# A two-layer gated cross-attention and expert kernel: the Front's calls in another order, and the shared expert split four and four around the routed experts

### What does this kernel compute?

```python
x = x + tanh(g_xattn[0]) * L0_xattn(layernorm(x), ctx)   # one head; query half and pooled context half
x = x + tanh(g_ffn[0])   * L0_ffn(layernorm(x))          # shared expert + 3 of 15 routed experts + residual
x = x + tanh(g_xattn[1]) * L1_xattn(layernorm(x), ctx)   # 8 heads, strided head mask
x = x + tanh(g_ffn[1])   * L1_ffn(layernorm(x))          # 2 of 8 experts, chosen per sequence by its first token

# L0_ffn
shared  = gelu(x @ sW1 + sb1) @ sW2 + sb2                # 128 -> 512 -> 128, every token
weights = softmax(x @ gW + gb); topv, topi = top_k(weights, 3)
routed  = sum over the 3 chosen e of topv * (gelu(x @ rW1[e] + rb1[e]) @ rW2[e] + rb2[e])   # 128 -> 256 -> 128
return shared + routed + x

# L1_ffn
_, idx = top_k(x[:, 0, :] @ Wr + br, 2)
return mean over the 2 chosen of (gelu(x @ W1[idx] + b1[idx]) @ W2[idx] + b2[idx])
```

### What does the change do?

The lists of calls of the Front and of layer 1 are put into another fixed order on ScalarE, VectorE and TensorE. The shared expert does four groups ahead of the routed experts and leaves four to the last block. There its loop is taken apart into single calls (late_hidden, late_outputs, late_back, late_gelu, late_copy, late_split, late_add), which stand among layer 1's calls in the three lists and use layer 1's PSUM banks; they write their own scratch in the room of the expert weights. combine(u) of the last four units waits for the unit's late add, layer 1's first transpose_rows waits for all late adds, and the first hidden and outputs calls wait for the late calls on their banks. A scratch of the places table moves from uT to hc, so that uT is kept. The core of the diff:

```diff
-        moved = uTf[:, 0:NT * K0 * (E0 - 1)].rearrange("p (c e) -> p c e", e=E0 - 1)
+        moved = hcf[:, 0:NT * K0 * (E0 - 1)].rearrange("p (c e) -> p c e", e=E0 - 1)
...
-        EARLY = NQ - 2
+        EARLY = NQ - 4
...
-                save_probabilities(1)
-                high_half(15)
-                similarity_exp(2)
-                high_half(16)
-                normalise_first(4)
...
-                save_tokens(5)
+                high_half(15)
+                save_tokens(7)
+                gate_exp(0)
+                high_half(16)
                 save_probabilities(3)
-                gate_exp(0)
...
+                choose(3)
+                add_normalised(2)
+                add_normalised(3)
+                count(2)
                 hat_weights(5)
-                gate(2)
                 add_attention(4)
+                place(3)
                 second_scales(4)
                 product(6)
                 hat_weights(6)
-                gate(3)
+                count(3)
                 split_low(4)
                 add_attention(5)
                 second_scales(5)
+                gate(2)
+                choose(4)
+                split_low(5)
+                place(4)
                 add_normalised(4)
+                hat_weights(7)
+                gate(3)
                 product(7)
-                hat_weights(7)
-                add_normalised(5)
-                split_low(5)
+                count(4)
                 add_attention(6)
+                choose(5)
                 second_scales(6)
-                choose(4)
-                count(4)
+                place(5)
+                add_attention(7)
                 split_low(6)
                 gate(4)
-                place(4)
-                add_attention(7)
...
             m_st, m_one = sem("m1_stored"), sem("m1_one")
+            l_h, l_hf, l_lo, l_y, l_yc, l_t, l_x = (sem("late_" + s) for s in (
+                "h_psum", "gelu", "split", "y_psum", "y_copied", "t_psum", "x"))
+            late_hf = [spare[:, 3072 + 512 * k:3584 + 512 * k] for k in range(2)]
+            late_yT = [spare[:, 4096 + QTOK * k:4096 + QTOK * (k + 1)] for k in range(2)]
+            late_hid = hcf.bitcast(F16).rearrange("p (g h c t) -> p g h c t", g=2, h=2, c=4)
+            LATE_LAST = 4 * (NQ - EARLY) - 1
+
+            def late_chunk(g, c):
...
-                for c in range(4):
-                    shared_hidden(EARLY, c, pe)
-                shared_outputs(EARLY, 0, pe, late_mix, first=True)
-                shared_outputs(EARLY + 1, 1, pe, late_mix, last=True)
-                shared_back(EARLY + 1, 1, pe, late_mix)
+                def late_hidden(g, c):
+                    q, cs, o = late_chunk(g, c), slice(c * P, (c + 1) * P), HB[c % 2][:]
+                    ug, ul = (uT[:, h, g * QTOK:(g + 1) * QTOK] for h in range(2))
+                    after(pe, l_hf, q - 2)
+                    mm(o, S1[:, 0, cs], ug, start=True, stop=False)
+                    mm(o, S1[:, 1, cs], ug, start=False, stop=False)
+                    mm(o, S1[:, 0, cs], ul, start=False, stop=True).then_inc(l_h, 1)
+
+                def late_outputs(g, c):
+                    k, cs = g % 2, slice(c * P, (c + 1) * P)
+                    if c == 0:
+                        after(pe, l_yc, g - 1 - EARLY)
+                        mm(YB[:], b2a[:], GT[:, g * QTOK:(g + 1) * QTOK], start=True, stop=False)
+                    after(pe, l_lo, late_chunk(g, c))
+                    mm(YB[:], S2[:, 0, cs], late_hid[:, k, 0, c, :], start=False, stop=False)
+                    mm(YB[:], S2[:, 1, cs], late_hid[:, k, 0, c, :], start=False, stop=False)
+                    ins = mm(YB[:], S2[:, 0, cs], late_hid[:, k, 1, c, :], start=False, stop=(c == 3))
+                    if c == 3:
+                        ins.then_inc(l_y, 1)
+
+                def late_back(g):
+                    after(pe, l_yc, g - EARLY)
+                    after(pe, l_x, g - 1 - EARLY)
+                    for j in range(TQ):
+                        ins = nc.tensor.transpose(TU[:, j * P:(j + 1) * P], late_yT[g % 2][:, j * P:(j + 1) * P], ident)
+                    ins.then_inc(l_t, 1)
 
                 def transpose_tokens(u):
...
                 def transpose_rows(u):
+                    if u == 0:
+                        after(pe, l_x, NQ - 1 - EARLY)
...
                 def hidden(b):
+                    if b < 2:
+                        after(pe, l_hf, LATE_LAST)
...
                 def outputs(b):
+                    if b == 0:
+                        after(pe, l_yc, NQ - 1 - EARLY)
...
+                late_hidden(4, 0)
+                late_hidden(4, 1)
+                late_hidden(4, 2)
+                late_outputs(4, 0)
+                late_outputs(4, 1)
+                late_hidden(4, 3)
+                late_outputs(4, 2)
+                late_hidden(5, 0)
+                late_hidden(5, 1)
+                late_hidden(5, 2)
+                late_hidden(5, 3)
+                late_outputs(4, 3)
+                late_hidden(6, 0)
+                late_back(4)
+                late_outputs(5, 0)
+                late_outputs(5, 1)
+                late_hidden(6, 1)
+                late_outputs(5, 2)
+                late_hidden(6, 2)
+                late_outputs(5, 3)
+                late_hidden(6, 3)
+                late_hidden(7, 0)
                 transpose_tokens(0)
+                late_hidden(7, 1)
                 scores(0)
+                late_outputs(6, 0)
+                late_hidden(7, 2)
+                late_outputs(6, 1)
+                late_outputs(6, 2)
+                late_back(5)
+                late_outputs(6, 3)
+                late_hidden(7, 3)
                 transpose_probabilities(0)
+                late_outputs(7, 0)
                 attention_output(0)
                 transpose_tokens(1)
+                late_back(6)
+                late_outputs(7, 1)
+                late_outputs(7, 2)
+                late_outputs(7, 3)
...
             def _(act):
-                for g in range(EARLY, NQ):
-                    for c in range(4):
-                        shared_gelu(g, c, act, late_mix)
-                shared_copy(EARLY, 0, act, late_mix)
-                shared_copy(EARLY + 1, 1, act, late_mix)
+                def late_gelu(g, c):
...
+                    q = late_chunk(g, c)
+                    after(act, l_h, q)
+                    after(act, l_lo, q - 2)
+                    nc.scalar.activation(late_hf[c % 2], HB[c % 2][:], ACT.Gelu, bias=cols[:, V_SB1 + c:V_SB1 + c + 1], scale=UN1
+                                         ).then_inc(l_hf, 1)
+
+                def late_copy(g):
+                    after(act, l_y, g - EARLY)
+                    after(act, l_t, g - 2 - EARLY)
+                    nc.scalar.copy(late_yT[g % 2], YB[:]).then_inc(l_yc, 1)
 
...
+                late_gelu(4, 0)
+                late_gelu(4, 1)
+                late_gelu(4, 2)
+                late_gelu(4, 3)
+                late_gelu(5, 0)
+                late_gelu(5, 1)
+                late_gelu(5, 2)
+                late_gelu(5, 3)
+                late_copy(4)
+                late_gelu(6, 0)
+                late_gelu(6, 1)
+                late_gelu(6, 2)
                 normalise(0)
+                late_gelu(6, 3)
                 stage_tokens(0)
+                late_copy(5)
+                late_gelu(7, 0)
                 exponentials(0)
+                late_gelu(7, 1)
+                late_gelu(7, 2)
+                late_copy(6)
                 stage_probabilities(0)
                 normalise(1)
+                late_gelu(7, 3)
                 stage_tokens(1)
+                normalise(2)
+                late_copy(7)
                 second_normalise(0)
+                exponentials(1)
+                stage_tokens(2)
                 stage_rows(0)
...
                 nc.vector.memset(bias_one, 1.0 / SW).then_inc(m_one, 1)
-                s_link = Chain(dve, s_lk)
-                for g in range(EARLY, NQ):
-                    shared_split(g, g % 2, dve, s_link, late_mix)
-                for g in range(EARLY, NQ):
-                    shared_add(g, g % 2, dve)
...
 
+                def late_split(g, c):
+                    k = g % 2
+                    after(dve, l_hf, late_chunk(g, c))
+                    after(dve, l_y, g - 2 - EARLY)
+                    link(nc.vector.tensor_scalar(late_hid[:, k, 0, c, :], late_hf[c % 2], SH, None, ALU.mult))
+                    nc.vector.scalar_tensor_tensor(late_hid[:, k, 1, c, :], late_hf[c % 2], SH, late_hid[:, k, 0, c, :],
+                                                   ALU.mult, ALU.subtract).then_inc(l_lo, 1)
+
+                def late_add(g):
+                    after(dve, l_t, g - EARLY)
+                    nc.vector.scalar_tensor_tensor(xq(g), tiles(TU[:]), tgs[:, 0:1], xq(g), ALU.mult, ALU.add).then_inc(l_x, 1)
+
...
                 def combine(u):
```

(357 more changed lines are left out.)

138 lines of the change are left out of this document (59 added, 79 removed).

### Where does the old version spend its time?

The page is one execution under the profiler, slowest core; times in us unless marked ns, Lnnn a source line. Parts: engine busy times, 40 slices in busy tenths (PEclk is TensorE's granted clock), DMA queues, the critical chain, the costliest instruction groups (busy, mean ns, idle before and its releaser), DMA issues. The chain is left out here.

```text
span 524.6 us, 9866 instructions
## 1 busy us (share of the span) xinstructions
PE 390.9 (75%) x2616; PEld 274.3 (52%) x2616; DVE 365.5 (70%) x1289; ACT 243.6 (46%) x527; POOL 270.1 (51%) x307
## 2 busy tenths in 40 slices
PE   1488599886978366998999999959234585758985
PEld 1164387654656222344888788733123464547763
DVE  1878849798398867474777767666577766888731
ACT  1678534333044342342677767624222446547541
POOL 3145200577772777750344444447777777774021
PEclk9877869895895558799999999979655577577697
DMA  7790000011110114412777988722121332332241
GB/s 209 214 292 2 6 6 5 32 59 54 55 51 16 51 51 131 121 35 50 145 179 164 166 174 174 155 62 53 50 55 53 91 94 53 90 95 77 72 134 48
DMA packets 68189, 47.53 MB, mean 91 GB/s; under 512 B 40188, under 2 KB 61772, under 8 KB 68140
## 3 DMA queue, kind: packets, MB, share of 16 engines
q1 hardware_dynamic: 55755, 22.93, 18.1%
q0 software_dynamic: 9952, 22.96, 16.0%
q10 hardware_dynamic: 2432, 1.05, 0.7%
HBM read 15.93 MB, written 18.62 MB: 66 GB/s over the span
## 5 line engine op out<-in xcount | busy, mean ns | idle before, releaser
L601 POOL DMA_INDIRECT sorted_rows<-hc,pos x96 | 98.0, 1020 | 70.2 <-DVEq L1073 41.8
L1915 POOL DMA_INDIRECT AT<-expert_rows,places x96 | 92.3, 962 | 32.2 <-issue 27.4
L1722 POOL DMA_DIRECT2D expert_rows<-AT x62 | 44.4, 716 | 71.6 <-ACT AT L1806 70.6
L1799 ACT ACTIVATE AT<-bank,WE 128x256 f32<-128x256 f32 x124 | 52.1, 471 | 30.4 <-PE bank L1743 30.2
L1756 PE MATMUL bank<-WE,hcT 128*128 x248 | 50.6, 222 | 0.6 <-DVE hcT L1777 0.6
L1757 PE MATMUL bank<-WE,hcT 128*128 x248 | 48.9, 223 | 0.0
L1758 PE MATMUL bank<-WE,hcT 128*128 x248 | 47.9, 220 | 0.0
L1776 DVE TENSOR_SCALAR hcT<-AT 128x512 f16<-128x512 f32 x62 | 26.6, 429 | 26.1 <-ACT AT L1799 26.0
L1777 DVE SCALAR_TENSOR_TENSOR hcT<-AT,hcT 128x512 f16<-128x512 f32 x62 | 42.9, 692 | 2.1
L2252 DVE SCALAR_TENSOR_TENSOR X<-AT,gk,X 128x128 f32<-128x128 f32 x96 | 27.6, 348 | 8.9 <-DMA AT<-expert_rows,places 8.3
L1923 POOL DMA_DIRECT2D out<-X x16 | 11.5, 741 | 36.6 <-DVE X L2318 32.0
(11 more groups left out here) (297 smaller groups left out, 1083.1 us busy)
## 6 DMA issues: line engine op xcount, KB each, us to landing
expert_rows<-AT POOLq DMA_DIRECT2D x62, 128.0 KB, 2.8
hcT<-ME SPq DMA_DIRECT2D x32, 129.0 KB, 2.1
out<-X POOLq DMA_DIRECT2D x16, 128.0 KB, 2.4
sorted_rows<-zeros SPq DMA_DIRECT2D x15, 128.0 KB
sorted_rows<-hc,pos POOLq DMA_INDIRECT x96
AT<-expert_rows,places POOLq DMA_INDIRECT x96, 2.5
WE<-in_L_ffn_rW SPq DMA_DIRECT2D x1, 1024.0 KB, 9.9
WE<-in_L_ffn_rW SPq DMA_DIRECT2D x2, 512.0 KB, 8.4
```

Of the source, the lines that this page charges most:

```text
L601: nc.gpsimd.indirect_dma_start(out=sorted_rows, out_offset=bass.IndirectOffsetOnAxis(ap=pos[:, n * NK + c:n * NK + c + 1], axis=0), in_=u1 ...
L1722: pool.dma_start(expert_rows[bass.ds(b * BLK, BLK), :].rearrange("(t q) d -> q t d", q=P), ys[k]).then_inc(x_st[k], 16)
L1799: ins = nc.scalar.activation(hf[par][:, s], HB[par][:, s], ACT.Gelu, bias=bias[c], scale=UN1)
L1915: nc.gpsimd.indirect_dma_start(out=y[:, c, :], out_offset=None, in_=expert_rows, in_offset=bass.IndirectOffsetOnAxis(ap=places[:, at:at + ...
```

### How fast was the old version?

| | us |
|---|---|
| time, median of 3 runs | 524.79 (523.67 to 527.65) |
| time of the profiled execution | 526.41 |
| span of the profiled execution | 524.6 |
| TensorE matmul busy | 390.9 (75%) |
| VectorE busy | 365.5 (70%) |
| ScalarE busy | 243.6 (46%) |
| GpSimd busy | 270.1 (51%) |
| mean granted TensorE clock | 0.798 of full |

### Did it help?

New time over old: 0.9645, so faster.

The changed kernel takes 506.9 us (505.73 to 507.24) against 524.2 us for the kernel before, a ratio of 0.9645 (95% interval 0.9601 to 0.9689). The span of the profiled execution is 505.4 us against 524.6.

What follows compares the result with a forecast made beforehand. The prediction took the expert stage to open at the later of the shared expert's and row loads' ends, and gathers to pace layer 1: 524.8 - 12, about 512.5 us, other gains and costs offsetting; range 502 to 522.

Steps and rivals of the forecast that it cites:

- The first step: Opening of the expert stage: two groups fewer end the shared expert 13.6 us earlier, at 232.8; alone this wins only 3.0 us.
- The second step: Scatters ahead of the expert stage: closing GpSimd's 9.05 us wait for place(4) ends row loads at 234.3, opening it 12 us sooner.
- The third step: Layer 1 behind the experts: gathers set the pace, moved groups fall into time others wait for rows; up to 3 us cost.
- The way to a slower kernel: place(4) gains nothing, two moved groups (6.78 us each) join layer 1's chain, a late combine stops gathers: about 535 us.
- the Front's other moves: Front's reordering beyond closing the place(4) gap: about 3 us of gain, set against up to 3 us of layer 1 cost.

### Why was the prediction right in its direction, and where its steps missed?

The main cause of the outcome: the expert stage opens at the later of two ends, that of the shared expert and that of the transposed row loads behind the scatters, and the change moves both. With the split alone the kernel took 521.6 us, with the Front's new order alone 519.4, beside 523.6 for the kernel before; with both it takes 506.9. Each half by itself brought the first expert matmul forward by about 3 us (2.96 and 3.12), because the other end then held it; both together brought it forward by 17.15 us, of the 19.2 us by which the two profiled spans differ.

- The first step said that two early groups fewer would win only 3.0 us by themselves, as the row loads then end last. That was right: with the split alone the shared expert ended at 233.6 us (232.8 forecast), the row loads at 243.1, and TensorE stood idle for 11.6 us ahead of the first expert matmul.
- The second step sized the earlier end of the row loads by one gap alone, the 9.05 us in which GpSimd waited for place(4), and had them end at 234.3, now the later of the two ends. This term missed. The gap closed (the last instruction of place(4) began at 146.2 us instead of 167.2), but the first scatter was also issued 9.3 us earlier (86.4 instead of 95.7), because VectorE began choose(0) at 76.5 us instead of 85.6, and the 96 transfers took 95.8 us of GpSimd instead of 98.0. The last scatter ended 19.5 us earlier, the row loads 16.7 us earlier, at 226.6, and the shared expert stayed the later end. The forecast gain there was 12 us, the measured one 17.15. The row loads moved less than the scatters: they now start 6.0 us behind the last zero-filling transfer of SyncE (issued until 215.0 us), as they started 5.9 us behind the last scatter before. The traces show what holds them: with the old order SyncE waited 16.4 us for the scatters ahead of the row loads, with the new one 1.3 us for the zero filling and not for a scatter. No run moved the zero filling, so what an earlier one would bring is not shown.
- The end of the shared expert was forecast at 232.8 us and came at 229.2. The two groups were sized rightly, 13.54 us (2 x 6.77). The other 3.6 us of its 17.15 were not in the forecast of this end, and the change did not aim at them: TensorE took up the loop 0.81 us earlier (207.49 instead of 208.30), and came from there to the first add in 9.80 us instead of 12.60, at a higher granted clock (below). The 0.81 us are within what executions differ by: in two other runs with the new order TensorE took up the loop at 207.97 and 205.94 us.
- The third step said that layer 1 is paced by the gathers and takes the two moved groups for at most 3 us. It took them for nothing in the two traces: from the first gather to the end of the span it was 173.6 us before and 172.3 after, with GpSimd waiting 0.6 us for VectorE. A trace of the split alone, with the same layer 1, had 176.4 us there, in the slowest of its ten executions, so this is shown to within a few us. The way to a slower kernel, a late combine that stops the gathers, did not come about in the changed kernel. It is real, though: with the four late groups as one loop ahead of layer 1, and layer 1's lists as before, combine(0) began 30.1 us after the first gather, the gathers of unit 2 waited 3.92 us, and the kernel took 510.4 us.
- The total, 512.5 us forecast and 506.9 measured, is off by the terms of the two ends, the row loads and the shared expert: the expert stage opened 5 us earlier than the sum allowed. The sum had set up to 3 us of gain from the Front's other moves against as much cost in layer 1; the gain was larger, and no cost showed.

The gathers are bound by their issue on GpSimd, 96 times 0.97 us busy and 0.3 between, while the DMA engines are busy for about a quarter of the time in that stretch (0.25 before, 0.24 after). This fits what the Trainium skill says in "DMA: Bandwidth & Descriptors", section SWDGE vs HWDGE vs iDMA: transfers that GpSimd issues, indirect ones among them, have their descriptors worked out in software on GpSimd. The trace agrees as far as it shows GpSimd's time for each transfer; it doesn't show what that time is spent on.

### What carries over to other kernels?

Where a stage opens at a barrier, list the end of every engine's work ahead of it, not only the last one's: a change that moves one end alone is worth no more than the distance to the next, here 3 us out of 17, and a trial of either half would have looked hardly worth keeping. Work can be moved for nothing under a stream that another engine paces, as long as the consumer that frees the stream's slots stays within its slack; what stands ahead of that consumer in its engine's list must fit into the time in which it waits for its rows anyway. Here six late splits did, as combine(0) still waited 5.65 us for its rows, and a loop of four whole groups did not. When scatters stream back to back, look at when the first one starts as well as at the gaps.

### What did the runs show of the hardware?

The clock of the matmuls behind a wait on TensorE went with the length of that wait. In the shared expert TensorE has to wait for the table of blocks. Below stand the first matmul behind that wait, and the windows of all engines around it, before and after. The columns of a window are its start and end, its length, the busy time (and the number of instructions) of PE, PEld (the weight loads of TensorE), DVE, ACT and POOL, then the granted clock of TensorE (PEclk), the busy share of the DMA engines, and the GB/s that they moved:

```profile
208.30 0.60 PE L433 MATMUL bank<-uT,S 128*128 x1 [4.97 <-DVE tab L1607]
```

```profile
204.00:208.00 4.00, 0.00 (x0) 0.00 (x0) 3.49 (x13) 0.69 (x1) 3.09 (x4) 0.92 0.47 139
208.00:212.00 4.00, 3.70 (x6) 0.91 (x7) 1.26 (x2) 1.16 (x2) 3.09 (x4) 0.50 0.60 172
212.00:216.00 4.00, 4.00 (x12) 1.78 (x11) 0.76 (x3) 0.69 (x1) 3.09 (x4) 0.50 0.48 141
```

```profile
207.49 0.38 PE L431 MATMUL bank<-uT,S 128*128 128x512 f16 x1 [2.47 <-DVE tab L1605]
```

```profile
204.00:208.00 4.00, 1.53 (x10) 0.48 (x8) 2.86 (x12) 0.57 (x1) 3.08 (x4) 1.00 0.53 160
208.00:212.00 4.00, 4.00 (x11) 1.24 (x10) 1.12 (x2) 1.34 (x3) 3.08 (x4) 0.69 0.53 152
212.00:216.00 4.00, 4.00 (x20) 2.08 (x19) 2.16 (x4) 1.70 (x3) 0.32 (x1) 0.88 0.49 142
```

Before, TensorE reached this wait early, working at the higher of its two levels (2.4 GHz), stood idle for 4.97 us, and then ran at 0.50, the lower level (1.2 GHz), for the next 8 us; a matmul of 128x512 took about 0.63 us until 217.2 us, and 0.38 from 217.6 on. After, it reached the wait later, having worked at the lower level until 202.5 us and at the higher from there, and stood idle for 2.47 us. It then ran at the higher level for 2 us, at the lower for some 4 us (from 209.5 to 213.4) and at the higher again, 0.69 and 0.88 on the mean of the two windows. From the end of the wait to the shared expert's first add it was 12.60 us before and 9.80 after, the 2.8 us above.

The pattern goes with the Front's order in the other three runs. With the old Front and the split the wait was 4.89 us, the clock of the same two windows 0.50 and 0.50, and the stretch to the first add 12.43 us. With the new Front alone these were 2.71 us, 0.73 and 0.84, and 9.82 us. With the new Front and the late groups in one loop the wait was 2.46 us and the stretch 9.80. The Trainium skill says in "TensorE: Matmul & The Clock Gate", section What's actually happening: "the default state is throttled, and activity releases the throttle." The traces agree with it as far as they go: the level was low behind the long idle stretch and rose while matmuls ran. That the shorter wait is what made the low stretch shorter is argued from these five traces; no run changed the wait alone, and what TensorE did ahead of the wait differed as well.
